# Node sums carried through the two projections instead of second normalised rows

**Trace summary.** How to read it: one execution, slowest core, us unless ns; L and a number is a source line. 1 busy time by engine, 2 the same in 40 slices (tenths; PEclk the granted TensorE clock), 3 DMA queues, 4 the chain that set the end, 5 groups by cost and what they waited for, 6 DMA issues and landing times.

```text
span 210.4 us, 3096 instructions
## 1 busy us (share of the span) xinstructions
PE 187.8 (89%) x1014; PEld 148.8 (71%) x1014; DVE 138.7 (66%) x389; ACT 80.0 (38%) x219; POOL 46.1 (22%) x72
## 2 busy tenths in 40 slices
PE   6999799999999999997976992999995899988992
PEld 2798667857775775455654492999993789877981
DVE  5466336757875787698985701967662888793673
ACT  2100122399457745857464100000005676652230
POOL 7402100020041704625555000000000333322000
PEclk9999999999999999999997899599999999997698
DMA  6999579877305081674888775000000000000155
GB/s 211 335 400 402 146 170 182 186 206 216 110 0 185 27 194 33 166 208 101 201 244 238 228 197 113 3 2 0 3 0 0 0 5 0 0 0 3 35 146 180
DMA packets 19944, 26.69 MB, mean 127 GB/s; under 512 B 4438, under 2 KB 14978, under 8 KB 19595
## 3 DMA queue, kind: packets, MB, share of 16 engines
q1 hardware_dynamic: 19672, 25.92, 44.9%
q10 hardware_dynamic: 144, 0.39, 0.7%
q0 software_dynamic: 112, 0.18, 0.3%
HBM read 19.17 MB, written 7.31 MB: 126 GB/s over the span
## 4 chain that ended last, share of the span: by engine, by line
PE 70%; DVE 11%; DMA 8%; ACT 3%; issue 2%; POOL 2%; SPq 2%; DVEq 0%; ACTq 0%; POOLq 0%
PE bank L983 20%; PE bank L952 16%; PE bank L1058 13%; PE bank L1121 4%; DMA xbuf<-in_xT 3%; DMA VG<-gate_rows 3%; PE bank L997 3%; PE bank L1007 2%; DVE u L717 2%; PE bank L1096 2%; DVE h L691 2%; DMA gate_rows<-xbuf 2%; PE bank L965 2%; PE bank L1084 2%; PE bank L1006 2%
## 5 line engine op out<-in xcount | busy, mean ns | idle before, releaser
L1058 PE MATMUL bank<-VG,toep_sb 111*111 111x128 f32 (+1 forms) x256 | 34.7, 302 | 4.4 <-DVE zc L691 3.9
L1058 PEld LDWEIGHTS bank<-VG,toep_sb 111*111 111x111 f32 x256 | 33.5, 191 | 6.1 <-DVE zc L691 4.2
L651 ACT COPY zc<-bank 64x144 f32<-64x144 f32 (+1 forms) x54 | 14.2, 263 | 43.9 <-PE bank L1074 42.7
L544 POOL TENSOR_SCALAR stage<-stage,rsum 127x192 f32<-127x192 f32 x24 | 18.1, 767 | 37.9 <-DVE rsum L752 37.9
L590 ACT ACTIVATE zc<-bank,convw_sb 128x504 f32<-128x504 f32 (+5 forms) x25 | 18.3, 734 | 19.4 <-PE bank L983 19.1
L983 PE MATMUL bank<-uTA,wlinA_sb 128*128 128x504 f32 (+5 forms) x50 | 24.6, 574 | 0.7 <-ACT uTB L575 0.7
L731 DVE SCALAR_TENSOR_TENSOR zc<-bank,convw_sb,zc 128x490 f32<-128x490 f32 (+3 forms) x25 | 16.9, 678 | 9.9 <-ACT zc L590 9.9
L983 PE MATMUL bank<-uTB,wlinB_sb 128*128 128x504 f32 (+5 forms) x50 | 23.4, 549 | 0.0
L691 DVE TENSOR_TENSOR zc<-bank,VG 111x512 f32<-111x512 f32 x16 | 11.0, 690 | 15.8 <-DMA VG<-gate_rows 9.4
L952 PE MATMUL bank<-wproj_sb,VG 128*127 128x192 f32 x120 | 21.0, 327 | 0.4 <-DVE h L691 0.4
L952 PEld LDWEIGHTS bank<-wproj_sb,VG 128*127 128x127 f32 x120 | 19.6, 189 | 2.1 <-issue 2.0
(11 more groups left out here) (86 smaller groups left out, 297.0 us busy)
## 6 DMA issues: line engine op xcount, KB each, us to landing
VG<-in_xT SPq DMA_DIRECT2D x10, 381.0 KB, 8.8
token_rows<-stage SPq DMA_DIRECT2D x6, 567.0 KB
VG<-token_rows SPq DMA_DIRECT2D x18, 189.0 KB
xbuf<-in_xT SPq DMA_DIRECT2D x8, 381.0 KB, 16.1
toep_sb<-filter_rows SPq DMA_DIRECT2D x3, 660.8 KB
out_rows<-h SPq DMA_DIRECT2D x9, 189.0 KB
toep_sb<-filter_rows SPq DMA_DIRECT2D x3, 327.8 KB
strip_sb<-filter_rows SPq DMA_DIRECT2D x3, 327.8 KB
```

The costliest lines, as they stand in the source:

```text
L544: ins = nc.gpsimd.tensor_scalar(s, s, rsum[:, t, i:i + 1], None, ALU.mult)
L651: nc.scalar.copy(to, src[:, g, :, 1:]).then_inc(vT_copied, 1)
L1058: ins = mm(y_block(n)[:, :, j:j + wide], toep[i][:, d, :], V3[:, :, d:d + wide], start=True, stop=True)
```

**Timings so far.**

| what | value |
|---|---|
| measured time, median of 3 | 212.89 us |
| the profiled execution's own time | 212.23 us |
| its span in the profile | 210.4 us |
| TensorE (PE) busy | 187.8 us, 89% |
| VectorE (DVE) busy | 138.7 us, 66% |
| ScalarE (ACT) busy | 80.0 us, 38% |
| GpSimd (POOL) busy | 46.1 us, 22% |
| chain that ended last | PE 70%, DVE 11%, DMA 8% |

**Reference program.**

```
h = embed(x)                                   # [64, 37, 192]
n = layernorm(h)
z = conv3(n @ W_lin.T + b_lin)                 # 3*192 channels: two gates, v
v = z[v part] + n
for i in 0, 1:
    v = v + softmax(gate_i) * long_conv(filter_i, v)
h = h + (v + v @ W_out.T + b_out)
all_logits = layernorm(h) @ weights_in.T       # 21 nodes
walk = start at node 0, ten steps: node = min(2*node + 1 + (logit > 0), 20)
h = h + sum over the walk of gelu(logit) * weights_out[node]
```

**Patch.** The mean of a row is taken out of the node weights instead of out of the row: column sums by two small products with ones, then a subtraction. These 21 centred columns stand behind the last chunk of the input projection (64 channels, now 85), so the sums of the normalised rows come out beside v, and pass through the short convolution with the weights 0, 0, 1. A copy per tile in `v_tokens` keeps them. A second set of 21 columns, the centred weights multiplied with the output matrix and added to themselves, stands behind the output projection (192 columns, now 213). In `residual` the kept sums, times the reciprocal of the first normalisation's factor, are added to these. The sign is known before the second normalisation's factor; the factor is applied per lot in `walk`. The second normalisation, its turns, their copies and `logits` are gone, and walks, turns and final additions have other places in the order.

```diff
+        def projected(ch):
+            return ZCH[ch][1] + (NODES if ch == len(ZCH) - 1 else 0)
...
+        WALKS = {8: [(0, 0)], 9: [(0, 1)], 10: [(0, 2)], 11: [(0, 3)], 16: [(1, 0)], 17: [(1, 1)]}
+        TURNED = {13: [0], 14: [1]}
+        ROWS_AT = {14: [0], 15: [1], 16: [2], 17: [3]}
+        def lots_behind(t):
+            return WALKS.get(t, []), TURNED.get(t, []), ROWS_AT.get(t, [])
...
         def f_bank(p):
-            return bank[(0, 1, 4, 3)[p % 4]]
+            return bank[2 + p % 2]
...
             def gelu(k):
-                act.wait_ge(signs_ready, 2 * (k + 1))
-                nc.scalar.activation(act_[k], logits_of(k), ACT.Gelu).then_inc(gelu_ready, 1)
+                act.wait_ge(scaled, k + 1)
+                nc.scalar.activation(act_[k], act_[k], ACT.Gelu).then_inc(gelu_ready, 1)
...
             def v_tokens(t):
...
+                nc.vector.tensor_copy(scores[:, t], v_bank(t)[0:ROWS, D:D + NODES])
...
+            dve.wait_ge(w_summed, 1)
+            for w, rows, c in ((wlinA_sb, 128, 0), (wlinB_sb, 64, 1)):
+                nc.vector.scalar_tensor_tensor(w[0:rows, ZC:], bank[6][0:rows, 0:NODES], -1.0 / D, wffi_sb[0:rows, c],
+                                               ALU.mult, ALU.add).then_inc(w_centred, 1)
...
+            nc.vector.reciprocal(spread[:, :], rstd[:, :]).then_inc(spread_ready, 1)
+            dve.wait_ge(wsum_ready, 1)
+            for w, wc, rows, at_ in ((woutA_sb, wlinA_sb, 128, 0), (woutB_sb, wlinB_sb, 65, 64)):
+                tt(w[0:rows, D:], bank[7][0:rows, at_:at_ + NODES], wc[0:rows, ZC:], ALU.add).then_inc(w_added, 1)
...
+            def residual(t):
+                dve.wait_ge(o_ready, t + 1)
+                if t == 0:
+                    dve.wait_ge(spread_ready, 1)
+                o = bank[4 + t % 2][0:ROWS, :]
+                tt(h[:, t], o[:, 0:D], h[:, t], ALU.add).then_inc(h2_ready, 1)
+                nc.vector.scalar_tensor_tensor(scores[:, t], scores[:, t], spread[:, t:t + 1], o[:, D:D + NODES],
+                                               ALU.mult, ALU.add).then_inc(scored, 1)
+                moments(t, h2_ready, st2_ready, mv2_ready)
...
                 elif part == 1:
+                    ts = LOT_TILES[k]
+                    dve.wait_ge(rstd2_ready, ts[-1] // 2 + 1)
+                    tt(a, scores[:, ts[0]:ts[-1] + 1], rstd[:, ts[0]:ts[-1] + 1].unsqueeze(2).broadcast_to([ROWS, n, NODES]),
+                       ALU.mult).then_inc(scaled, 1)
...
-            def normalise_again(p):
-                if p >= USLOTS // 2:
-                    dve.wait_ge(n2T_ready, p - USLOTS // 2 + 1)
-                normalise(PAIRS[p], rstd2_ready, n2_ready, 2)
             for t in range(TILES):
-                residual([t])
-                if t >= 2 and t % 2 == 0:
-                    normalise_again(t // 2 - 1)
-                if FIRST_WALK <= t < FIRST_WALK + 4:
-                    walk(0, t - FIRST_WALK)
-            normalise_again(TILES // 2)
-            for part in range(4):
-                walk(1, part)
-            for p in pairs_of(0):
-                rows_out(p)
+                residual(t)
+                walks, _, pairs = lots_behind(t)
+                for k, part in walks:
+                    walk(k, part)
+                for p in lots_behind(t - 1)[2]:
+                    rows_out(p)
+            walk(1, 2)
+            walk(1, 3)
             for part in range(4):
                 walk(2, part)
-            for p in range(2, len(PAIRS)):
+            for p in range(4, len(PAIRS)):
                 rows_out(p)
...
-            warm_up(WARM_MOVE)
+            pe.wait_ge(w_late, 16 * 4)
+            pe.wait_ge(vtok_ready, TILES)
+            for rows, first, at_ in ((128, 0, 0), (D + 1 - 128, 128, 64)):
+                dst = bank[7][0:rows, at_:at_ + NODES]
+                mm(dst, woutT_sb[:, 0, first:first + rows], wlinA_sb[:, ZC:], start=True, stop=False)
+                ins = mm(dst, woutT_sb[0:64, 1, first:first + rows], wlinB_sb[0:64, ZC:], start=False, stop=True)
+            ins.then_inc(wsum_ready, 1)
+            warm_up(WARM_MOVE, rewarm)
...
             def project(t):
...
                 if t >= 2:
-                    pe.wait_ge(h2_ready, t - 1)
-                mm(bank[4 + t % 2][0:ROWS, 0:D], vTA[s % 2][:, cols], woutA_sb[:, :], start=True, stop=False)
-                mm(bank[4 + t % 2][0:ROWS, 0:D], vTB[s % 2][:, cols], woutB_sb[:, :], start=False,
+                    pe.wait_ge(scored, t - 1)
+                dst = bank[4 + t % 2][0:ROWS, 0:D + NODES]
+                mm(dst, vTA[s % 2][:, cols], woutA_sb[:, :], start=True, stop=False)
+                mm(dst, vTB[s % 2][:, cols], woutB_sb[:, :], start=False,
                    stop=True).then_inc(o_ready, 1)
...
                 project(t)
-                for p in turned_behind(t):
-                    turn(p, n2_ready, n2T_ready, n2T_copied)
-                    turned += 1
-                for g in logits_behind(t):
-                    logits(g)
...
+                _, turned, pairs = lots_behind(t)
+                for g in turned:
+                    c_turn(g)
+                for p in pairs:
+                    tree_out(p)
+            for g in LOTS[1] + LOTS[2]:
+                c_turn(g)
+                for p in pairs_of(g):
+                    tree_out(p)
```

More of the change, by code:

```diff
@@ L69, with build @@
 LOT_OF = [k for k, lot in enumerate(LOTS) for _ in lot]
-def build(nc, xT, wproj, posb, wlinA, wlinB, convw, woutA, woutB, filt, fpar, lags, ident, wffi, wffo, out):
+def build(nc, xT, wproj, posb, wlinA, wlinB, convw, woutA, woutB, woutT, filt, fpar, lags, ident, wffi, wffo, out):
     ctx = ExitStack()
@@ L86, in build @@
         pos_sb = sb("pos_sb", [ROWS, 2, D])
-        wlinA_sb = sb("wlinA_sb", [128, ZC])
-        wlinB_sb = sb("wlinB_sb", [128, ZC])
+        wlinA_sb = sb("wlinA_sb", [128, ZC + NODES])
+        wlinB_sb = sb("wlinB_sb", [128, ZC + NODES])
         convw_sb = sb("convw_sb", [128, len(ZCH), 6])
         kz = sb("kz", [128, len(ZCH), 2])
-        woutA_sb = sb("woutA_sb", [128, D])
-        woutB_sb = sb("woutB_sb", [128, D])
+        woutA_sb = sb("woutA_sb", [128, D + NODES])
+        woutB_sb = sb("woutB_sb", [128, D + NODES])
+        woutT_sb = sb("woutT_sb", [128, 2, D + 1])
+        scores = sb("scores", [ROWS, TILES, NODES])
+        spread = sb("spread", [ROWS, TILES])
         wffi_sb = sb("wffi_sb", [128, 2, NODES])
@@ L174, in build @@
         vTB = [zlast[:, (2 + k) * WIDE:(3 + k) * WIDE] for k in range(2)]
-        n2TA, n2TB = uTA, uTB
         tflat = toep_sb[0][0:ROWS, :]
@@ L190, in build @@
         stay = [part(len(ts)).rearrange("p (t n) -> p t n", n=1) for ts in LOT_TILES]
-        coefT = sb("coefT", [128, 2, BATCH * ROWS])
-        warm = coefT[:, :, :].rearrange("p a b -> p (a b)")
+        coefT = xflat[:, 0:2 * BATCH * ROWS].rearrange("p (a b) -> p a b", a=2)
+        warm = VG_sb[:, 0:512]
+        rewarm = wproj_sb[:, :, :].rearrange("p a b -> p (a b)")[:, 0:512]
         WARM_START, WARM_MOVE = 2, 4
@@ L253, in build @@
         rstd2_ready = sem("rstd2_ready")
[L254 to L257, removed]
+        w_summed, w_centred = sem("w_summed"), sem("w_centred")
+        wsum_ready, w_added = sem("wsum_ready"), sem("w_added")
+        spread_ready = sem("spread_ready")
+        scored = sem("scored")
+        scaled = sem("scaled")
         gelu_ready = sem("gelu_ready")
@@ L407, in f_bank @@
         def f_bank(p):
-            return bank[(0, 1, 4, 3)[p % 4]]
[L411 to L415, removed]
+            return bank[2 + p % 2]
+        WALKS = {8: [(0, 0)], 9: [(0, 1)], 10: [(0, 2)], 11: [(0, 3)], 16: [(1, 0)], 17: [(1, 1)]}
+        TURNED = {13: [0], 14: [1]}
+        ROWS_AT = {14: [0], 15: [1], 16: [2], 17: [3]}
         def cT_bank(g):
-            return bank[5 if g % 2 else 7]
+            return bank[6 if g % 2 else 7]
         THREE = len(ZCH) * (len(STEPS) - 2)
@@ L454, in _ @@
                 load(t)
-            for dst, src in ((ident_sb[:, :], ident), (wlinA_sb[:, :], wlinA), (wlinB_sb[:, :], wlinB),
-                             (convw_sb[:, :, :], convw)):
+            for dst, src in ((ident_sb[:, :], ident), (wlinA_sb[:, 0:ZC], wlinA), (wlinB_sb[:, :], wlinB),
+                             (convw_sb[:, :, :], convw), (wffi_sb[:, :, :], wffi)):
                 sp.dma_start(dst, src).then_inc(w_rest, 16)
@@ L467, in _ @@
                 load(t)
-            for dst, src in ((woutA_sb[:, :], woutA), (woutB_sb[:, :], woutB),
-                             (wffi_sb[:, :, :], wffi), (wffo_sb[:, :], wffo)):
+            for dst, src in ((woutA_sb[:, 0:D], woutA), (woutB_sb[:, :], woutB),
+                             (woutT_sb[:, :, :], woutT), (wffo_sb[:, :], wffo)):
                 sp.dma_start(dst, src).then_inc(w_late, 16)
@@ L579, in _ @@
                 nc.scalar.activation(env[:, c], lags_sb[:, 0:SEQ], ACT.Exp, scale=fpar_sb[:, c, 0:1]).then_inc(env_exp, 1)
```

(70 more changed lines are left out.)

**Forecast.** The prediction took TensorE, with VectorE nearly as busy, to bound the last quarter. The last addition near 199.5 us instead of 206.20 gives back 7 us, less 1 us earlier is 6: 206.8 us, range 203 to 211.

**Effect.** The edit saved 5.8% of the run time.

The changed kernel takes 199.78 us (median of 4 runs, 198.08 to 200.72) beside 212.75 us for the kernel before (4 runs, 210.02 to 213.75): a ratio of 0.942, 95% interval 0.930 to 0.955. The forecast was 206.8 us with a range of 203 to 211, so the direction was right and the gain was about twice the forecast. The traced execution took 200.72 us, its span is 198.9 us. Executions of one kernel fall into faster and slower ones (beside the first four experiments the kernel before took 209.41 to 210.81 us in 11 of 17 executions and 212.65 to 214.12 us in six), and every ratio here compares the faster ones, so it need not be the quotient of the two medians.

A forecast was written before the change was run, and what follows sets the result against it.

The forecast's parts named there:

- up to 1 us: Much earlier than the last stage, where TensorE mostly bounds: a copy of 21 columns per tile costs up to 1 us.
- The last stage: Last quarter of the span: TensorE and the nearly as busy VectorE both relieved; last addition near 199.5 us, giving back 7 us.
- the sum: Tail from 163.0 us: 19 residuals 19.4 us, walks and additions 7.3, last residual near 190, last addition near 199.5.
- the added operation: Last stage, per tile: a small combined multiply-add of about 0.17 us, spacing residuals about 1.02 us instead of 0.85.
- The last tile's moments: End of the last residual: near 190 us, as before, after 19 residuals (19.4 us) and 7.3 us of walks and additions.
- 9.5 were forecast: Behind the last residual: rest of two walks about 5 us, six final additions and the last turn about 4 us.
- The rival forecast, 215 us: TensorE, waiting per tile, gets the lower clock; projections take twice their time, middle-stage copies delay gates; slower: chance 0.11.
- The new places of walks and additions: Before the last residual: first walk about 3.3 us, half the second 1.8, four final additions of 0.56; together 7.3 us.

The follow-up runs named there:

- the first four experiments: Kernel before with standstill filled, ratio 1.002; changed kernel with two filling products, 0.954, with TensorE's removed work back, 0.999, with VectorE's normalisations back, 0.984.

**Why the prediction was right in direction and too small.**

**The main cause of the outcome.** Two things made the kernel faster. In the last stage both engines that filled it, TensorE and VectorE, were relieved: the time from the first residual (the first addition of a projected tile to h) to the last addition fell from 43.2 to 36.7 us, 6.5 of the 11.5 us between the two traces. Another 4.3 us lie ahead of that stage, where a loss of up to 1 us had been forecast. There the last chunk of the input projection went from 64 to 85 channels, which freed TensorE from a costly small form in the first stage: that width alone, put into the kernel before, took off 3.9 us (ratio 0.981, 0.977 to 0.986). In this pair of traces, 2.0 of the 4.3 us are re-laid gates that came earlier, and 2.3 us are the products with filter values, which ran at a higher clock; that the clock has a share in the measured time is not shown.

**The last stage: forecast and measured agree.** The prediction counted 36.5 us from the first residual to the last addition (163.0 to 199.5); it was 36.7 us (158.74 to 195.44). It held that VectorE was nearly as busy as TensorE, so that relieving TensorE alone would gain little. The runs bear that out from both sides. With the 19 normalisations of VectorE put back alone, the stretch took 43.2 us, as before the change, and the kernel 206.25 us instead of 199.78. With TensorE's turns and products put back alone, it took 46.8 us and the kernel 209.69 us. ScalarE's copies of the second normalised rows were gone in both runs, and what these were worth by themselves was not tested. In the run with TensorE's work the added turns and products stood directly ahead of every projection, which is not where all of it stood before the change, so its size is an upper one. Either relief alone would have been worth little or nothing in this stage.

**That the sum came so near is in part luck.** Two of its parts were off by over 2 us each, in opposite directions. Within a step of four tiles, residuals were forecast at 1.02 us apart and came 0.90 to 0.93 us apart (158.74, 159.64, 160.57): the added operation was sized at 0.17 us and takes 0.227 us, but the steps of one tile overlap. Over whole steps it was 0.99 us per tile (158.74, 162.70, 166.66), and not by VectorE's work alone, as the sum had it: until 169 us the chain runs on ScalarE's copies of the turned v, 0.28 us each, and on TensorE's projections and turns, with VectorE only just behind them (idle for 0.25 to 0.27 us in four tiles). The last tile's moments ended 24.8 us after the first residual (183.55), where 27 were forecast. Behind them 11.9 us passed until the last addition, where 9.5 were forecast. The end of the changed kernel shows why, in stretches (us, busy time of PE, PEld, DVE, ACT and POOL with their counts, then the granted clock as a share of full speed, DMA share, GB/s) and in the timeline of VectorE:

```profile
189.00:191.00 2.00, 1.34 (x6) 0.82 (x5) 0.45 (x1) 0.57 (x1) 0.00 (x0) 0.50 0.58 187
191.00:193.00 2.00, 2.00 (x8) 1.93 (x7) 0.56 (x1) 0.00 (x0) 0.00 (x0) 0.50 0.02 6
```

```profile
192.05 0.56 DVE L689 TENSOR_TENSOR h<-bank,h 127x384 f32<-127x384 f32 x1 [2.60 <-PE bank L1133]
```

TensorE, busy for only 1.82 of the 5 us from 180 to 185, was then granted half its clock, and VectorE waited up to 2.60 us for a pair of products.

**The step that failed: "up to 1 us" lost in the earlier stages.** The prediction had the last stage begin at 163.0 us, or up to 1 us later; it began at 158.74 us. It saw in the earlier stages only a copy of 21 columns on VectorE. The widening of the last chunk, named in the diff, was passed over as free. In fact it was a gain. In the kernel before, the two turns of a tile's v took 0.45 us from start to start of the next product, because of the second one with 64 rows on 64 columns; with 85 on 85 they take 0.18 to 0.19 us. Over 19 tiles that is about 5 us of TensorE (19 times 0.26), in a stage in which TensorE was busy for 30.0 of 30 us from 30 to 60 and again from 60 to 90 us. The first product with a gate (VectorE's first multiplication with the re-laid gates), at 130.7 and 131.7 us in two traces of kernels without the width, came at 127.6 us with the width alone and at 125.9 to 128.7 us in five traces of kernels with the whole change or nearly all of it. The changed kernel's own trace, at 128.7, is the latest of these: there the first four products of the input projection, begun at 27.04 us, took 3.62 us, where the kernel before took 1.96. The chains of the changed kernel and of the kernel before have it (start us, us, what), in this order:

```profile
27.04 3.62 PE bank L996 x4
```

```profile
26.83 1.96 PE bank L983 x4
```

The Trainium skill has a sentence that may bear on these rows: "Mode switching requires drain" (TensorEngine Tiling (Array Packing), section Tiling Modes). Whether a plain turn of 64 on 64 is such a switch is not said there; the trace agrees in so far as the smaller turn lasted longer (0.32 us against 0.24 us) and what stood behind it started later. What makes the turn of 64 on 64 dear stays open.

**The clock in the filter products.** In the traces of the two kernels, 2.4 us of the difference are the 192 products with filter values behind the gates, at 26.51 us before and 24.13 us after. The kernel before stood still for 3.95 us ahead of them and ran on at a granted clock of 0.50, 1.2 GHz; the changed kernel stood still for 0.61 us and kept 1.00. Filling the standstill in the kernel before with four products that nothing reads brought the filter products to 24.13 us, and taking two of the four filling products from the changed kernel brought them back to 26.20 us, so the standstill is the cause of the slow form. What it is worth at the end stays open: the first of these runs did not get faster (ratio 1.002, 0.996 to 1.008), and in its one trace the clock was low later, 0.66 from 160 to 165 us; the loss of the second lies within the intervals. The clock therefore has no share in the outcome that could be called shown.

**The rival forecast, 215 us.** It needed TensorE, waiting for VectorE at each tile, to fall to the lower clock. In the changed kernel the clock stayed at 1.00 from 160 to 185 us, with TensorE busy for 4.87, 4.54, 3.40, 4.75 and 1.82 us of each 5; it fell only behind that, at the end.

**The new places of walks and additions.** They were part of the forecast sum. With the old places put back into the changed kernel it took 199.72 us, the same; VectorE has the same work to do either way. The prediction's sum counted this work on both sides of the last residual, so its total does not depend on the places.

**What to carry to other kernels.**

Where two engines are both nearly full, work has to be taken from both; in this change the work of either one, put back alone, cost the last stage all that it had gained (43.2 and 46.8 us, against 36.7 us with both relieved and 43.2 us before). When a diff changes the shape of an existing instruction, look up that instruction's starts in the timeline, and not its duration only: a smaller form among larger ones can be the dearer one, and widening it can pay.

**What the runs showed of the hardware.**

On TensorE a turn of 64 rows on 64 columns between turns of 128 on 128 lasted 319 ns, and one of 85 on 85 lasted 238 ns; with the starts of the neighbours counted in, the pair cost 0.45 and 0.19 us. The products of the input projection with 64 output channels were dearer as well, 0.90 us from the start of a chunk's first two products to the start of the next two (63.77 to 64.67 us in the kernel before with the standstill filled) against 0.85 us for 85 channels (62.35 to 63.20 us in the changed kernel with the normalisations put back).

In the filter products, TensorE was granted 0.50 of its clock behind a standstill of 3.36, 3.95 and 4.13 us (the last with the wider chunk alone); behind 0.61 and 1.14 us it kept 1.00.
